# Second graph layer: row normalisation moved to ScalarE and GpSimd, batch coefficients of both tiles in one pass

**Profile.** The page is one execution under the profiler, slowest core; times in us unless marked ns, Lnnn a source line. Parts: engine busy times, 40 slices in busy tenths (PEclk is TensorE's granted clock), DMA queues, the critical chain, the costliest instruction groups (busy, mean ns, idle before and its releaser), DMA issues. The chain is left out here.

```text
span 913.1 us, 12635 instructions
## 1 busy us (share of the span) xinstructions
PE 781.3 (86%) x4589; PEld 653.7 (72%) x4589; DVE 579.8 (63%) x1268; ACT 427.1 (47%) x738; POOL 211.5 (23%) x503
## 2 busy tenths in 40 slices
PE   2998988898999999488695899399779999999994
PEld 1998756678888778365332777289769899899993
DVE  4466796776677676599765899767723354443533
ACT  1233885565566555355573676211124434434341
POOL 1033451211010010477102775000001212112122
PEclk9799998998999999699997899689969999999998
DMA  4321600000000000000000000000000000000001
GB/s 145 93 78 36 204 0 1 1 0 1 1 1 1 1 1 0 1 1 1 1 0 0 2 1 1 1 1 1 0 1 1 13 24 13 24 24 13 24 18 41
DMA packets 14654, 17.55 MB, mean 19 GB/s; under 512 B 1152, under 2 KB 10112, under 8 KB 14464
## 3 DMA queue, kind: packets, MB, share of 16 engines
q1 hardware_dynamic: 14592, 16.74, 6.0%
HBM read 12.54 MB, written 4.19 MB: 18 GB/s over the span
## 5 line engine op out<-in xcount | busy, mean ns | idle before, releaser
L662 ACT ACTIVATE gates<-ps,lbias 128x512 f32<-128x512 f32 (+1 forms) x252 | 149.4, 637 | 100.7 <-PE ps L111 94.4
L610 POOL TENSOR_TENSOR H<-hf,H 128x512 fp32r<-128x512 f32 (+1 forms) x36 | 51.7, 1437 | 237.4 <-DVE H L690 237.4
L109 PE MATMUL ps<-H,lstm 128*128 128x512 f32 (+1 forms) x252 | 95.6, 379 | 6.9 <-ACT gates L662 4.8
L110 PE MATMUL ps<-H,lstm 128*128 128x512 f32 (+1 forms) x252 | 94.2, 374 | 0.0
L111 PE MATMUL ps<-H,lstm 128*128 128x512 f32 (+1 forms) x252 | 93.6, 372 | 0.0
L1399 ACT ACTIVATE f_h<-ps 128x512 f32<-128x512 f32 x96 | 57.5, 599 | 70.3 <-PE ps L111 66.7
L130 DVE TENSOR_TENSOR f_a<-ps,f_a 128x512 fp32r<-128x512 f32 x32 | 22.1, 692 | 97.0 <-ACT f_a L123 97.0
L109 PE MATMUL ps<-hs,lstm 128*128 128x512 f32 (+1 forms) x144 | 55.6, 386 | 21.0 <-DVE hs L693 21.0
L681 DVE TENSOR_TENSOR hf<-gates,tanc 128x512 f32<-128x512 f32 (+1 forms) x72 | 67.1, 931 | 3.4 <-ACT tanc L649 2.6
L704 DVE TENSOR_TENSOR ig<-gates 128x512 f32<-128x512 f32 (+1 forms) x36 | 22.0, 611 | 66.3 <-ACT gates L662 66.3
L109 PEld LDWEIGHTS ps<-H,lstm 128*128 128x128 f32 x252 | 48.7, 193 | 19.3 <-ACT gates L662 8.2
(11 more groups left out here) (239 smaller groups left out, 1853.9 us busy)
## 6 DMA issues: line engine op xcount, KB each, us to landing
xt<-in_xt SPq DMA_DIRECT2D x16, 256.0 KB, 2.7
out<-f_res SPq DMA_DIRECT2D x16, 256.0 KB, 2.3
lraw<-in_lstm_w SPq DMA_DIRECT2D x1, 2048.0 KB, 9.4
late_raw<-in_late_w SPq DMA_DIRECT2D x1, 768.0 KB, 4.2
whole<-in_whole_w SPq DMA_DIRECT2D x1, 576.0 KB, 4.1
gnn<-in_gnn_w SPq DMA_DIRECT2D x1, 192.0 KB, 2.4
row_i<-in_src SPq DMA_DIRECT2D x1, 128.0 KB, 4.1
row_i<-in_dst SPq DMA_DIRECT2D x1, 128.0 KB, 4.1
```

Source lines behind the costliest of these rows:

```text
L109: nc.tensor.matmul(out, wh, xh, start=start, stop=False)
L110: nc.tensor.matmul(out, wh, xl, start=False, stop=False)
L610: nc.gpsimd.tensor_tensor(lo_, L.cols(hf[:, q, 0:L.n]), f32(hi_), ALU.subtract).then_inc(H_done, 1)
L662: nc.scalar.activation(gates[:, q, g, 0:L.n], ps[:, 4 * q + g, 0:L.n], ACT.Tanh if g == 2 else ACT.Sigmoid, bias=m.lbias[:, col:col + 1]). ...
```

**Starting point.**

| what | value |
|---|---|
| time, median of 3 runs (lowest, highest) | 911.75 us (911.38, 911.87) |
| time of the profiled execution | 914.87 us |
| its span | 913.1 us, 12635 instructions |
| TensorE busy (matmul) | 781.3 us, 86% |
| VectorE busy | 579.8 us, 63% |
| ScalarE busy | 427.1 us, 47% |
| GpSimd busy | 211.5 us, 23% |
| L863, batch statistics on VectorE, x32 | 20.8 us |
| L857, row normalisation on VectorE, x64 | 18.2 us |
| L913, product with W1 on TensorE, x64 | 29.9 us |
| L981, product with W2 on TensorE, x61 | 29.4 us |

**Computes.**

```python
def _layernorm(x, axis=-1, eps=1e-05):
    m = jnp.mean(x, axis=axis, keepdims=True)
    v = jnp.var(x, axis=axis, keepdims=True)
    return (x - m) / jnp.sqrt(v + eps)

def _L1_gnn_ref(features, A, W1, b1, g1, be1, W2, b2, g2, be2):
    def _batchnorm(x, gamma, beta):          # over all 64*128 rows
        mu = jnp.mean(x, axis=0)
        var = jnp.var(x, axis=0)
        return (x - mu) * jax.lax.rsqrt(var + EPS) * gamma + beta
    ...                                      # A_hat: normalised adjacency
    agg = jnp.einsum('nm,bmd->bnd', A_hat, features)
    x = agg.reshape(-1, d)                   # d = 128, hidden 256, out 128
    h = jax.nn.relu(_batchnorm(x @ W1.T + b1, g1, be1))
    out = h @ W2.T + b2
    out = _batchnorm(out, g2, be2)
    return out.reshape(b, n, -1)

x = _layernorm(x + _L0_gnn_ref(...), axis=-1)
x = _layernorm(x + _L1_gnn_ref(...), axis=-1)
```

**Modification.** In `l1_first` the row normalisation leaves VectorE: ScalarE takes three of the four batches of a group as x * rstd + (-mean * rstd), behind its evictions of the same slot, and GpSimd the fourth. VectorE gathers mean and variance with one `bn_aggr` for each batch, GpSimd adds epsilon and raises to the power -0.5, and VectorE multiplies to get the shift. The first batch statistic of group i-5 now stands ahead of that multiplication in VectorE's order. `batch_coef` treats both halves at once, with a power on GpSimd in place of reciprocal and square root. In `l1_second` each product waits for its own ReLU, and VectorE evicts group g ahead of counting group g-1.

```diff
-def batch_coef(nc, v, act_wait, chain, stats, gamma, beta, scale, shift, tmp, rec_sem, root_sem):
-    chain(nc.vector.bn_aggr(tmp[:, 0:2], stats))
-    chain(nc.vector.tensor_scalar(tmp[:, 2:3], tmp[:, 1:2], EPS_NORM, None, ALU.add))
-    nc.vector.reciprocal(tmp[:, 3:4], tmp[:, 2:3]).then_inc(rec_sem, 1)
-    v.wait_ge(root_sem, act_wait)
-    chain(nc.vector.tensor_tensor(scale, gamma, tmp[:, 4:5], ALU.mult))
-    chain(nc.vector.tensor_tensor(tmp[:, 5:6], tmp[:, 0:1], scale, ALU.mult))
-    chain(nc.vector.tensor_tensor(shift, beta, tmp[:, 5:6], ALU.subtract))
+def gather_rows(nc, v, mv, stats, g, counted, gathered):
+    v.wait_ge(counted, g + 1)
+    for b in range(g * GB, (g + 1) * GB):
+        last = nc.vector.bn_aggr(mv[:, b, :], stats[:, b, :])
+    last.then_inc(gathered, 1)
+def batch_coef(nc, v, pool_root, chain, stats, gamma, beta, scale, shift, mv, tmp, spread):
+    for t, s in enumerate(stats):
+        last = chain(nc.vector.bn_aggr(mv[:, t, :], s), wait=t == len(stats) - 1)
+    nc.vector.tensor_scalar(tmp[:, 0, :], mv[:, :, 1], EPS_NORM, None, ALU.add).then_inc(spread, 1)
+    v.wait_ge(pool_root, 1)
+    chain(nc.vector.tensor_tensor(scale, gamma, tmp[:, 1, :], ALU.mult))
+    chain(nc.vector.tensor_tensor(tmp[:, 2, :], mv[:, :, 0], scale, ALU.mult))
+    chain(nc.vector.tensor_tensor(shift, beta, tmp[:, 2, :], ALU.subtract))
...
-        ln = sb("c_ln", [128, 2, 4, GB])
-        eps = sb("c_eps", [128, 1])
+        mv = sb("c_mv", [128, B, 2])
+        below = sb("c_below", [128, B])
+        power = sb("c_power", [128, GB])
         st1 = sb("c_st1", [128, 2, NG, 6])
-        tmp = sb("c_tmp", [128, 2, 8])
+        mv1 = sb("c_mv1", [128, 2, 2])
+        tmp = sb("c_tmp", [128, 3, 2])
...
+        ON_ACT = GB - 1
...
             @block.gpsimd
             def _(pool):
-                nc.gpsimd.memset(eps[:, :], EPS_NORM).then_inc(made, 1)
+                nc.gpsimd.memset(power[:, :], -0.5).then_inc(made, 1)
+                pool.wait_ge(made, 1)
                 def slot(i, parity):
                     if live(i, 0):
-                        hold(pool, turned, i - 1, passed)
+                        wait(pool, turned, i - 1)
                         nc.gpsimd.tensor_tensor(hsum[:, parity, :], f32(H[:, HI, i, :]), f32(H[:, LO, i, :]),
                                                 ALU.add).then_inc(summed, 1)
-                    if live(i, 2):
-                        hold(pool, counted, i - 1, passed)
-                        hold(pool, normed, i - 3, passed)
-                        group_stats(nc, pool, S, ln[:, parity, :, :], i - 2, halves, passed)
+                    if live(i, 3):
+                        g = i - 3
+                        var = mv[:, g * GB:(g + 1) * GB, 1]
+                        pool.wait_ge(gathered, g + 1)
+                        nc.gpsimd.tensor_scalar(var, var, EPS_NORM, None, ALU.add).then_inc(guarded, 1)
+                        pool.wait_ge(guarded, g + 1)
+                        nc.gpsimd.tensor_tensor(var, var, power[:, :], ALU.pow).then_inc(ready, 1)
+                        pool.wait_ge(ready, g + 1)
+                        for b in range(ON_ACT, GB):
+                            x, n = group4(X[:, g, :])[b], g * GB + b
+                            nc.gpsimd.tensor_scalar(x, x, mv[:, n, 0:1], mv[:, n, 1:2], ALU.subtract,
+                                                    ALU.mult).then_inc(normed_p, 1)
                 slots(DEPTH, slot)
+                pool.wait_ge(spread, 1)
+                nc.gpsimd.tensor_tensor(tmp[:, 1, :], tmp[:, 0, :], power[:, 0:2], ALU.pow).then_inc(root, 1)
             @block.vector
             def _(v):
+                def judge(g, t):
+                    v.wait_ge(kept, 2 * g + t + 1)
+                    nc.vector.bn_stats(st1[:, t, g, :], pre1[:, t, g, :]).then_inc(judged, 1)
                 def slot(i, parity):
-                    u = (parity + 1) % 2
                     if live(i, 2):
                         v.wait_ge(turned, i - 1)
-                        add_and_count(nc, v, X, ps[:, 1, :], stats, i - 2, added, counted)
+                        nc.vector.tensor_tensor(X[:, i - 2, :], ps[:, 1, :], X[:, i - 2, :], ALU.add).then_inc(added, 1)
+                    if live(i, 5):
+                        judge(i - 5, 0)
                     if live(i, 3):
-                        v.wait_ge(rooted, i - 2)
-                        nc.vector.reciprocal(ln[:, u, 3, :], ln[:, u, 3, :]).then_inc(ready, 1)
+                        c = slice((i - 3) * GB, (i - 2) * GB)
                         v.wait_ge(ready, i - 2)
-                        for b, x in enumerate(group4(X[:, i - 3, :])):
-                            last = nc.vector.tensor_scalar(x, x, ln[:, u, 0, b:b + 1], ln[:, u, 3, b:b + 1],
-                                                           ALU.subtract, ALU.mult)
-                        last.then_inc(normed, 1)
+                        nc.vector.scalar_tensor_tensor(out=below[:, c], in0=mv[:, c, 0], scalar=-1.0, in1=mv[:, c, 1],
+                                                       op0=ALU.mult, op1=ALU.mult).then_inc(shifted, 1)
+                    if live(i, 2):
+                        v.wait_ge(added, i - 1)
+                        for b, x in enumerate(group4(X[:, i - 2, :])):
+                            last = nc.vector.bn_stats(stats[:, (i - 2) * GB + b, :], x)
+                        last.then_inc(counted, 1)
                     if live(i, 5):
-                        for t in range(2):
-                            v.wait_ge(kept, 2 * (i - 5) + t + 1)
-                            nc.vector.bn_stats(st1[:, t, i - 5, :], pre1[:, t, i - 5, :]).then_inc(judged, 1)
+                        judge(i - 5, 1)
+                    if live(i, 2):
+                        gather_rows(nc, v, mv, stats, i - 2, counted, gathered)
                 slots(DEPTH, slot)
                 v.wait_ge(judged, 2 * NG)
-                chain = Chain(v, chs)
-                for t in range(2):
-                    batch_coef(nc, v, t + 1, chain, st1[:, t, :, :].rearrange("p g s -> p (g s)"),
-                               m.vec[:, V_G1 + t:V_G1 + t + 1], m.vec[:, V_BE1 + t:V_BE1 + t + 1],
-                               m.bn1[:, 0, t:t + 1], m.bn1[:, 1, t:t + 1], tmp[:, t, :], rec, root)
+                batch_coef(nc, v, root, Chain(v, chs), [st1[:, t, :, :].rearrange("p g s -> p (g s)") for t in range(2)],
+                           m.vec[:, V_G1:V_G1 + 2], m.vec[:, V_BE1:V_BE1 + 2], m.bn1[:, 0, :], m.bn1[:, 1, :], mv1, tmp, spread)
             @block.scalar
             def _(act):
-                act.wait_ge(made, 1)
                 def slot(i, parity):
                     u = (parity + 1) % 2
                     if live(i, 4):
@@ -886,15 +904,13 @@
                             act.wait_ge(wide, 2 * (i - 5) + t + 1)
                             nc.scalar.activation(pre1[:, t, i - 5, :], ps[:, 2 * u + 2 + t, :], ACT.Identity,
                                                  bias=m.vec[:, V_B1 + t:V_B1 + t + 1]).then_inc(kept, 1)
-                    if live(i, 2):
-                        act.wait_ge(halves[3], i - 1)
-                        nc.scalar.activation(ln[:, parity, 3, :], ln[:, parity, 2, :], ACT.Sqrt, bias=eps[:, 0:1],
-                                             scale=1.0 / D).then_inc(rooted, 1)
+                    if live(i, 3):
+                        act.wait_ge(shifted, i - 2)
+                        for b in range(ON_ACT):
+                            x, n = group4(X[:, i - 3, :])[b], (i - 3) * GB + b
+                            last = nc.scalar.activation(x, x, ACT.Identity, bias=below[:, n:n + 1], scale=mv[:, n, 1:2])
+                        last.then_inc(normed, 1)
                 slots(DEPTH, slot)
-                for t in range(2):
-                    act.wait_ge(rec, t + 1)
-                    nc.scalar.activation(tmp[:, t, 4:5], tmp[:, t, 3:4], ACT.Sqrt).then_inc(root, 1)
             @block.tensor
             def _(pe):
@@ -902,6 +918,7 @@
                     u = (parity + 1) % 2
                     if live(i, 4):
                         pe.wait_ge(normed, i - 3)
+                        pe.wait_ge(normed_p, i - 3)
                         wait(pe, copied, i - 4)
                         mm_each(nc, ps[:, 0, :], X[:, i - 4, :], m.ahat[:, :]).then_inc(agged, 1)
...
+            @block.gpsimd
+            def _(pool):
+                nc.gpsimd.memset(power[:, :], -0.5).then_inc(made2, 1)
+                pool.wait_ge(made2, 1)
+                pool.wait_ge(spread2, 1)
+                nc.gpsimd.tensor_tensor(tmp[:, 1, :], tmp[:, 0, :], power[:, :], ALU.pow).then_inc(root2, 1)
             @block.scalar
             def _(act):
-                def slot(i, parity):
-                    if live(i, 0):
+                for i in range(NG):
+                    for t in range(2):
                         wait(act, prod, i - 1)
-                        for t in range(2):
```

(70 more changed lines are left out.)

**After the run.** Slower: a run takes 2.0% more time than it did.

The changed kernel took 930.23 us (median of 4 runs, 928.35 to 931.52) against 911.73 us before: ratio 1.0202, 95% interval 1.0181 to 1.0223. It is slower, by about 2%.

A forecast was written before the change was run, and what follows sets the result against it. The prediction took a ring through all engines, about 4.7 us a turn, to bound the changed first stage: 12.0 us lost there, with smaller terms +11.8 in all on 911.75, so 923.5 us, 80% range 916 to 930.

The forecast's parts named there:

- VectorE bounds the stage before: First stage before the change: VectorE has almost no idle time and TensorE waits for its rows, one group every 3.92 us.
- A ring through eviction, first statistic and multiplication: First stage: ScalarE's eviction, VectorE's statistic and multiplication, then ScalarE's normalisation delay TensorE's next group to about 4.7 us.
- Three activations estimated at 0.95 us: ScalarE's three 128-column normalisations in each first-stage slot, estimated at 0.95 us from a four-column activation of 0.297 us.
- A turn at the slower clock: First stage: the prediction has no clock term; it takes about 14 turns, all at 4.7 us, 65.8 us in total.
- 53.8 was reckoned: First stage of the kernel before: 13 x 3.92 + 2.88 = 53.8 us, against 65.8 after, so 12.0 us lost.
- A quicker fill: A quicker fill or shorter activations could take one or two us off the forecast time.
- Joint coefficients: Second aggregation (0.59 us) follows the first at once and one chain of small steps is saved, about -1.0 us.
- Product released by its own ReLU: Releasing the product by the first ReLU saves about 0.8 us, once.
- Later last count: Second stage stays bound by TensorE, and its delayed last count costs +0.7 us.
- a table load: A square-root table load may move to the third layer, costing up to +1.3 us.
- The strongest way to the other side: First-stage ring has more slack, VectorE's 3.5 us slot sets the pace, time near 905 us; faster was given 0.09.
- The sum itself: Whole kernel: all terms together add 11.8 us to 911.75, giving about 923.5 us.

**Why the prediction was right in its direction and too low in its size.**

The forecast was 923.5 us, 11.8 us slower; measured were 930.23 us, 18.5 us slower, 0.23 us above the upper end of the range of 916 to 930.

The main cause of the loss is that ScalarE's normalisation, placed last in its slot, closes two rings of nearly equal length, each of which allows one group in 4.8 to 4.9 us where one in 3.92 us was had before. A ring is here a chain of waits that leads from TensorE's aggregation of one group to its aggregation of the next, so that its length sets the slot. One ring runs from TensorE's products over ScalarE's two evictions to the normalisation by ScalarE's program order, the other over the first eviction, VectorE's first batch statistic and its multiplication. With the first statistic alone put back behind the multiplication on VectorE the slot was 4.81 us, with the normalisation alone moved between ScalarE's two evictions 4.88. With the normalisation ahead of both evictions and both statistics last on VectorE it was 3.85, and the kernel took 910.79 us against 912.08 us of the kernel before on the same chip.

- VectorE bounds the stage before, at 3.92 us a slot: right, it stood idle for 0.8 us in all from 398 to 441 us of that trace. Its load then fell, by more than foreseen, as four small aggregations and the multiplication, reckoned at 0.9 us, took 0.36 and 0.15 us. It bought nothing: VectorE waits 25.3 us for evictions in 13 slots of the changed kernel.
- A ring through eviction, first statistic and multiplication: it exists, with the legs as predicted (normalisation foreseen 3.7 us after the start of the aggregation, measured 3.57). But the prediction named it as the only one. Putting the statistic back behind the multiplication, which by that reading was estimated to bring the slot to about 4.1 us, took off 0.08 us. What was missed is that an instruction placed behind two evictions in an engine's program order waits for them as surely as by a semaphore: with the multiplication done 2.06 us earlier the normalisation still started only as the second eviction ended. That the two rings are almost equally long is chance; it kept this omission from showing in the time, but the repair that the reading suggests would not have worked.
- Three activations estimated at 0.95 us from a four-column one: this step failed. They took 1.26 us, 0.31 more, while the normalisation began 0.13 earlier than foreseen, so the turn was 4.88 instead of 4.7 us: over 14 turns 68.3 against 65.8, 2.5 us. The Trainium skill, ScalarE: Activation LUTs, section "What ACT_TABLE_LOAD costs", gives 186 ns plus 0.833 ns for each column, 93 ns for each pointer operand, and an overlap of 93 ns back to back; for 128 columns with pointer scale and bias that is an estimated 479 ns each, 1.25 us for three. The trace agrees, with 483 ns and 1.26 us.
- A turn at the slower clock was put at nothing: this failed too. With a granted clock of 0.50 up to 394 us the turn from the second aggregation to the third took 6.49 us, 1.6 more than the others. Two legs of the ring are TensorE's: the aggregation took 2.07 instead of 1.16 us, the product 2.62 instead of 1.88. With the normalisation moved between the evictions the second aggregation started just as long after GpSimd's last write of the LSTM stage, 14.34 us, but the clock had returned by then and that turn took 4.88 (387.62 to 392.50). These are one execution of each; why the clock returned later in the changed kernel stays open.
- The kernel before did these 14 slots in 53.4 us where 53.8 was reckoned. Together: 69.96 - 53.37 = 16.6 us lost, 12.0 predicted; 2.5 of the difference is the activations, 1.6 the clock, 0.5 this.
- A quicker fill might take off some: it didn't. The second aggregation started 0.58 us later than before, counted from the start of the stage.
- Joint coefficients: -1.0 predicted, -0.98 measured, although the power of two columns took 0.72 us. Product released by its own ReLU: -0.8 predicted, -0.71 measured.
- Later last count +0.7 and a table load of up to +1.3: both too high. From the first product with W2 to the first of the third layer the changed kernel lost 0.39 us: the last aggregation of statistics started 0.46 us later after the last eviction, the power in the last coefficient cost 0.28, and the products took 0.35 less. The table load did move to the third layer, at 507.35 us, but ended at 508.63, three microseconds ahead of the square root at 511.58.
- The strongest way to the other side, that the ring has slack and the lighter VectorE sets a slot of 3.5 us: nothing of it. Even with both rings cut the slot was 3.85.
- The sum itself: the terms that the prediction lists with a size add up to 10.9 us without the table load and to 12.2 with all of it. The 11.8 lies between them, and how it was reached is not said.

The measured pieces, 16.6 + 0.58 - 0.98 - 0.71 + 0.39, make the 15.9 us of the stretch from GpSimd's last write of the LSTM stage to the first product of the third layer; the medians differ by 18.5. The remaining 2.6 us were not located in a trace. Executions of one kernel differ too: the changed kernel took 931.32 and 931.52 us at a mean granted clock of 0.932, 928.35 and 929.14 at 0.936. The kernel before took 911.3 to 912.08 us in its nine runs at 0.936, and 914.87 in the profiled execution at 0.933. Compared at 0.936 alone the loss is an estimated 17.1 us (mean against mean, not all measured beside each other), between the two profiled executions 16.5 us. So about 1.4 of the 2.6 us may come from which executions the medians hold.

**What to carry to other kernels.**

Before moving work to a less busy engine, walk once around the pipeline from a piece of work to the same piece of the next slot, and add up durations. Count program order on an engine as a wait like any semaphore: what stands behind an eviction waits for that eviction's producer. Where a trace shows two releases ending within 0.06 us of each other, as here, cutting one can give almost nothing (0.08 us a slot for one, none for the other); try both alone and together. Work that releases the next slot belongs ahead of work that only drains this one: here reordering the same instructions was worth 1.03 us a slot. It paid for the loss and hardly more: the reordered kernel took 910.79 us against 912.08 us before the change.

**What the runs showed that was not expected.**

- GpSimd's power is dear for its size: 1.04 us for 4 columns, 0.72 for 2, 0.56 for 1. Its normalisation of one batch, 128 columns with two pointer operands, took 0.81 us.
- VectorE's aggregation of one row's statistics took 0.15 us, four of them 0.36: cheap beside the four normalisations of 1.12 us that they replaced.
- A pointer scale and bias make a 128-column activation cost 483 ns, 70% of the 687 ns of a 512-column eviction. Three of them, 384 columns in all, took 1.26 us where one eviction of 512 columns took 0.69: splitting a tile into single batches, to give each a bias of its own, is what costs here.
- The granted clock came back at different moments of the same work. In the changed kernel and in the one with the normalisation between the evictions the first aggregation starts 10.43 us after GpSimd's last write of the LSTM stage, and TensorE's idle times up to the second are the same (2.28 and 0.98 us ahead of the two aggregations). But the clock was back after some 14 us with the normalisation between the evictions and after some 18 us in the changed kernel (0.91 in 387 to 389 us of a stage entered at 373.28, against 0.50 in 392 to 394 us of a stage entered at 376.41). So TensorE's gaps up to there do not explain the later return. The window with the normalisation between the evictions:

```profile
387.00:389.00 2.00, 1.38 (x9) 1.19 (x10) 0.59 (x2) 0.75 (x3) 1.92 (x3) 0.91 0.06 12
```

- In two kernels the clock also fell once more near the end of the stage. With the first statistic put back behind the multiplication it was 0.57 in 452 to 456 us, and the last turn took 6.48 instead of 4.81 us (451.90 to 458.38); with the normalisation between the evictions it was 0.56 in 452 to 454 us, and the last turn took 5.64 instead of 4.88 us (451.10 to 456.74). In a ring with legs on TensorE such a stretch at the lower clock cost 0.8 to 1.7 us in these traces.
